# Five blocks finished by plain transposes, their last feature from sums, and their squares behind the exponentials

## The chip, the cores and the metric

The kernel runs on one core of one Trainium2 chip. The metric is the time of one execution on the device, in microseconds (us); less is better. Three runs of the kernel before are shown by their median. One more execution was taken with the hardware profiler, and all rows below come from it. Engines: PE is TensorE, PEld its weight loads, DVE VectorE, ACT ScalarE, POOL GpSimd, SP the engine that issues most DMAs.

## The reference

```python
x, adj           # (4096, 128) fp32; (4096, 4096) of 0 and 1, sparse, ones on the diagonal
y = norm(x, axis=-1, keepdims=True)
A = x @ x.T / (y @ y.T) * b
A = exp(tanh(A / 8.0) * 8.0) * adj
A = A / sum(A, axis=-1, keepdims=True)
out = layernorm(x + (A @ x) @ W.T + bias)        # over the 128 features, eps 1e-5
```

## The kernel before

The 4096 nodes form 8 blocks of 512, and a block 4 chunks of 128. The cosines are symmetric, so the kernel computes each of them once, for 36 **units** (a, k) with k <= a. A unit computes 512x512 cosines into the PSUM tile `S` (cosines, L954: 12 matmuls of fp16 high and low parts, 3 for each chunk, the last 6 of them after a wait for the mask of the unit before, `s_mD`). ScalarE applies tanh and exp in two halves (L530, L532). VectorE multiplies with the adjacency tile (masked_X L784, masked_D L793, two halves each; a diagonal unit has only D). The masked tile is aggregated with the values `v` into the PSUM tiles `accD` (for block a) and, turned, `accX` (for block k). Both use splits of the masked tile into fp16 high and low parts. For D, GpSimd makes them (high L427, low L434), in some units ScalarE the second high half (L554). For X there are two ways: "turned" units are transposed on TensorE into the PSUM tile `TZ` (turned, L976: `nc.tensor.transpose` of fp32 chunks, four calls for each k) and split by ScalarE (L539) and VectorE (low_X, L799). "Queued" units (`QUEUED`, 28, 30 and 32 among them) are split by ScalarE (high_queued, L547) and GpSimd (L417), and turned by two DMAs that SP issues. Each aggregate is added into `acc` by VectorE (add_X L811, add_D L816).

Every engine has its own in-order program, a loop over **steps** g. In step g ScalarE and VectorE work on the exponentials and masks of unit g and on the parts of unit g-1. TensorE makes the cosines of g, then (in a finishing step) the finish of a block, then the matmuls of g-1 and g-2. Units 27 to 34 are (7, 0) to (7, 7), unit 35 is (6, 6). Engines meet by semaphores only.

**Values and sums.** The weights are centred over the output features, so the 128 features of a value sum to zero. Only F = 127 of them are aggregated; row F of the aggregate is the sum of the weights A instead. `acc` holds features (and that sum) by nodes, and has to be turned back.

**The finish.** `FINISH` gives steps 30 to 35 the blocks `ORDER[0..5]` = 0, 1, 2, 3, 4, 5. finish(n) (L1068) turns a block into `TZ` by four fp32 matmuls with the matrix `restore` (128x129): the unit matrix for 127 features, scaled by `grow`, a column of -1 that makes the last feature as minus the sum of the others, and a column for the sum of A. finish waits for the block's last add (`s_acc`) and for the residual before (`s_y`). VectorE's residual(n) takes the reciprocals of the sums (L824) and makes y = TZ * reciprocal + x in four operations (L828); `xrow`, in which y is written over x, holds x minus its mean plus bias by then. ScalarE's variance(n) (L567) squares y with an accumulated sum in four operations, each followed by a read of the accumulator. Then come the standard deviation, for five blocks at once (deviation, L572), its reciprocal (L833), the product (GpSimd L466, for one block ScalarE L626) and the store. Blocks 5 (n = `LATE`) and 7 and 6 are finished after all others, block 6 by chunks (L1078, L1080).

The order of work that the change touches: on ScalarE in a finishing step g both halves of the exponentials, then the copies of unit g-1 and g, then `variance(FINISH[g])` at the end of the step; on VectorE add_X, add_D, residual, then the masks and low parts; on TensorE cosines(g), finish, and the rest.

Other helpers: `squaresP` holds GpSimd's squares of x for the norms, read for the last time in step 1 (L713). `f` is the scale of the values and `grow` its inverse.

Of the kernel before, what the change touches and what calls it, by code (L numbers as in the profile page):

```python
# [5 lines left out]
def adj_attention_layernorm(nc, x, xt, adj, wt, bias, b, out):  # L6
    fp32 = mybir.dt.float32
    fp16 = mybir.dt.float16
    ALU = mybir.AluOpType
    ACT = mybir.ActivationFunctionType  # L10
    AX = mybir.AxisListType

    P, NC, D = x.shape
    C = 4
    B = C * P
    NB = NC // C
    F = D - 1
# [8 lines left out]
    with ctx:  # L26
        def sb(name, shape, dt=fp32):
            return ctx.enter_context(nc.sbuf_tensor(name, shape, dt))
# [4 lines left out]
        def sem(name):  # L33
            return ctx.enter_context(nc.semaphore(name))

        xrow = sb("xrow", [P, NC, D])
# [8 lines left out]
        acc = sb("acc", [P, NC, P])  # L45
# [7 lines left out]
        ident = sb("ident", [P, P])  # L53
# [9 lines left out]
        f = sb("f", [P, 1])  # L63
# [10 lines left out]
        rs = sb("rs", [P, NC])  # L74
        var = sb("var", [P, NC])
# [4 lines left out]
        warm = sb("warm", [P, 5])  # L80
        junk = sb("junk", [P, C, D])
        squares = sb("squares", [P, C, D])
        squaresP = sb("squaresP", [P, 3 * C, D])
        bits = sb("bits", [P, NC], mybir.dt.int32)
        near = sb("near", [P, NC])
        step = sb("step", [P, NC])
        norm = sb("norm", [P, NC])
        gmax = sb("gmax", [P, 1])
        y = xrow

        S = pb("S", [P, C, B])
        TZ = pb("TZ", [P, 2, B])
# [63 lines left out]
        s_fT = sem("s_fT")  # L156
        s_rs = sem("s_rs")
        s_y = sem("s_y")
        s_ssy = sem("s_ssy")
        s_std = sem("s_std")  # L160
        s_rstd = sem("s_rstd")
# [102 lines left out]
        def block_of(J):  # L264
            return slice(C * J, C * J + C)
# [3 lines left out]

        def bc(t, J, n):  # L270
            return t[:, block_of(J)].unsqueeze(2).to_broadcast([P, C, n])

        def final_of(n):
            return TZ[:, :, 0:2 * (D + 2)].rearrange("p a (c n) -> p a c n", c=2)
# [195 lines left out]
        def _(act):  # L470
# [56 lines left out]
            def exponentials(t, h):  # L527
                half = S[:, 2 * h:2 * h + 2, :]
                act.wait_ge(s_S, 2 * t.g + h + 1)
                nc.scalar.activation(half, half, ACT.Tanh, scale=scale[:, :]).then_inc(s_tanh, 1)  # L530
                act.wait_ge(s_tanh, 2 * t.g + h + 1)
                nc.scalar.activation(half, half, ACT.Exp, scale=8.0).then_inc(s_E, 1)  # L532
# [30 lines left out]
            def variance(n):  # L563
                for c in range(C):
                    m = C * ORDER[n] + c
                    act.wait_ge(s_y, C * n + c + 1)
                    done = nc.scalar.activation(junk[:, c, :], y[:, m, :], ACT.Square, accum_out=var[:, m:m + 1])  # L567
                done.then_inc(s_ssy, 1)

            def deviation(chunks, n):  # L570
                act.wait_ge(s_ssy, n)
                nc.scalar.activation(std[:, chunks], var[:, chunks], ACT.Sqrt, scale=1.0 / D, bias=epsc[:, :]) \  # L572
                    .then_inc(s_std, 1)

# [3 lines left out]
            for g in range(UNITS):  # L578
                t, p1 = units[g], unit(g - 1)
                for h in range(2):  # L580
                    if g not in FINISH or h == 0:
                        exponentials(t, h)
                    if g in FINISH and h == 0:
                        exponentials(t, 1)
                    if t.queued and h == 1:
                        high_queued(t, 0)
                    if p1 is not None and p1.turned:
                        high_X(p1, h)
                    if t.queued and h == 1:
                        high_queued(t, 1)  # L590
                        high_D(t)
                    if g in PREP and g > 1 and h == 0:
                        J = PREP[g]
                        operand(J, TZ[:, 0, :])
                        value_high(J, by_chunk(TZ[:, 1, :]))
                        if J == LASTBLOCK:
                            value_whole(J, TZ[:, 1, :].rearrange("p (c n) -> p c n", n=D))
                if g == 0:
                    value(0, TZ[:, 0, :])
                if g == 1:  # L600
                    value(1, TZ[:, 1, :])
                    operand(2, TZ[:, 0, :])
                    value(2, TZ[:, 1, :])
                if g == 2:
                    for J in range(3):
                        value_high(J, v[J][:, :, 0:F])
                if g == UNITS - 1:
                    table_of(ACT.Sqrt, 4)
                if g in MEAN:
                    mean(MEAN.index(g))  # L610
                if g in FINISH and FINISH[g] < LATE:
                    variance(FINISH[g])
            def variance_of_chunk(c):
                m = C * LASTBLOCK + c
                act.wait_ge(s_yC, c + 1)
# [27 lines left out]
        def _(dve):  # L643
# [169 lines left out]
            def add_D(t):  # L813
                part = flat(acc[:, block_of(t.a), :])
                dve.wait_ge(s_aggD, t.g + 1)
                nc.vector.tensor_copy(part, accD[:, :]).then_inc(s_acc, 1)  # L816

            def residual(n):
                K = ORDER[n]
                sums = final_of(n)[:, :, :, D]  # L820
                if n == 0:
                    dve.wait_ge(s_xc, NB)
                dve.wait_ge(s_fT, n + 1)
                nc.vector.reciprocal(rs[:, block_of(K)].rearrange("p (a c) -> p a c", a=2), sums).then_inc(s_rs, 1)  # L824
                dve.wait_ge(s_rs, n + 1)
                for c in range(C):
                    m = C * K + c
                    nc.vector.scalar_tensor_tensor(y[:, m, :], final_of(n)[:, c // 2, c % 2, 0:D], rs[:, m:m + 1],  # L828
                                                   xrow[:, m, :], ALU.mult, ALU.add).then_inc(s_y, 1)
# [8 lines left out]
            for g in range(STEPS):  # L838
                t, p1, p2, p3 = unit(g), unit(g - 1), unit(g - 2), unit(g - 3)
                if p3 is not None and p3.pair and not p3.late and g < UNITS:  # L840
                    add_X(p3)
                if g == UNITS:
                    reciprocal_of_std(slice(0, C * LATE), 1)
                if p2 is not None and p2.closes and 0 < p2.g < UNITS - 1:
                    add_D(p2)
                if g in FINISH:
                    residual(FINISH[g])
                for h in range(2):
                    if t is not None and t.pair and (g not in FINISH or h == 0):
                        masked_X(t, h)  # L850
                    if t is not None:
                        masked_D(t, h)
                    if g == 2 and h == 1:
                        common_scale()
                    if g == UNITS - 1 and h == 0:
                        add_X(p2)
                    if g in FINISH and h == 0 and t.pair:
                        masked_X(t, 1)
                    if p3 is not None and p3.late and h == 1:
                        add_X(p3)  # L860
                    if p1 is not None and p1.turned:
                        low_X(p1, h)
                    if g in PREP and g > 1 and h == 0:
                        operand(PREP[g], TZ[:, 0, :])
                        value_low(PREP[g], by_chunk(TZ[:, 1, :]))
                    if g == 0 and h == 0:
                        sums_of_squares(3)
                if g == 0:
                    largest_weight()
                    sums_of_squares(4)  # L870
                if g == 1:
                    operand(2, TZ[:, 0, :])
                    add_D(units[0])
                    rest_of_norms()
                    largest_norm()
                if g == 2:
                    for J in range(3):
                        value_low(J, v[J][:, :, 0:F])
                    restored()
# [28 lines left out]
        def _(pe):  # L908
# [146 lines left out]
            def finish(n):  # L1055
                K = ORDER[n]
                pe.wait_ge(s_acc, last_add[K] + 1)
                if n:
                    pe.wait_ge(s_y, C * n)
                if n == 0:  # L1060
                    pe.wait_ge(s_restore, 1)
                if n < 6:
                    pe.wait_ge(s_LX, banks_read(LAST + 1 + n))
                if n == 0:
                    pe.wait_ge(s_lo, NB)
                    pe.wait_ge(s_vL, NB)
                for c in range(C):
                    done = nc.tensor.matmul(final_of(n)[:, c // 2, c % 2, 0:D + 1], acc[:, C * K + c, :],  # L1068
                                            restore[:, :], start=True, stop=True)
                done.then_inc(s_fT, 1)  # L1070
# [96 lines left out]
```

## Time and profile before

| | us |
|---|---|
| median of 3 runs | 333.92 |
| lowest, highest | 331.94, 334.12 |
| the profiled execution | 333.4 |
| its span, first to last instruction | 331.7 |
| TensorE busy | 318.3 (96%) |
| GpSimd busy | 277.7 (84%) |
| ScalarE busy | 255.8 (77%) |
| VectorE busy | 246.1 (74%) |

The span is from the first to the last instruction; what lies between it and the execution's time is outside the trace. A busy share is an average over the span. A matmul of 512 columns is shown with 0.38 us, but matmuls are pipelined, and the next one starts 0.216 us later; the chain of waits counts them by these distances. Likewise VectorE's and ScalarE's instructions overlap a little with the next one. Idle time is shown in brackets before an instruction, with what ended it. Steps 30 to 35 take the time from about 265 us on, and the tail begins at about 322 us.

### The profile page before, as it was taken

The numbers are of one execution on the slowest core, as the hardware profiler recorded it, in microseconds if no ns is written. First come the engines' busy times: TensorE is split into PE (matmuls) and PEld (weight loads), VectorE is DVE, ScalarE is ACT, GpSimd is POOL, SyncE is SP. The second block draws the span as 40 slices with busy tenths as digits, with TensorE's granted clock in tenths as the row PEclk, the third lists the DMA queues.
The fourth block names the chain that finished last, engine by engine and source line by source line (L and its number), as shares of the span: only waits on it lengthen the run. The fifth ranks groups of instructions, "written<-read, shape, count | busy, mean of one in ns | idle before, by whom it ended". The sixth has DMA issues, their size and how long they took to land.

```text
span 331.7 us, 4809 instructions
## 1 busy us (share of the span) xinstructions
PE 318.3 (96%) x1646; PEld 172.0 (52%) x1646; DVE 246.1 (74%) x363; ACT 255.8 (77%) x428; POOL 277.7 (84%) x200
## 2 busy tenths in 40 slices
PE   6979999999999999999999999899999999999994
PEld 5545554555455445545555554455545465464564
DVE  4799987679557875579767478776978677786766
ACT  6767978668966978787879669776959569688595
POOL 2551179988999999999999999999999959788745
PEclk9999999999999999999999999999999999999998
DMA  7999863897399379998579998699999997933006
GB/s 221 410 414 417 361 252 65 254 408 321 63 275 419 67 157 407 240 419 317 141 208 392 183 426 297 121 392 232 354 252 355 298 379 204 285 87 73 2 2 253
DMA packets 63480, 86.43 MB, mean 261 GB/s; under 512 B 51552, under 2 KB 52320, under 8 KB 55264
## 3 DMA queue, kind: packets, MB, share of 16 engines
q1 hardware_dynamic: 63312, 86.06, 79.3%
q8 instruction: 13, 0.21, 0.2%
q14 instruction: 11, 0.09, 0.1%
q10 hardware_dynamic: 144, 0.07, 0.1%
HBM read 71.43 MB, written 2.10 MB: 222 GB/s over the span
## 4 chain that ended last, share of the span: by engine, by line
PE 53%; POOL 23%; ACT 11%; DVE 7%; issue 5%; POOLq 0%; ACTq 0%
PE S L954 14%; POOL DL L434 12%; PE TZ L976 5%; POOL DH L427 5%; PE accD L1011 4%; PE accX L1029 4%; PE accX L1030 4%; PE accD L1003 4%; PE accX L1040 4%; PE accD L1005 4%; POOL XSL L417 4%; ACT S L530 3%; DVE M L793 3%; PE accD L989 3%; ACT S L532 3%
## 5 line engine op out<-in xcount | busy, mean ns | idle before, releaser
L434 POOL TENSOR_TENSOR DL<-M,DH 128x1024 f16<-128x1024 f32 x64 | 135.9, 2132 | 3.2
L530 ACT ACTIVATE S<-S,scale 128x1024 f32<-128x1024 f32 x72 | 78.5, 1090 | 48.7 <-PE S L954 46.6
L784 DVE SCALAR_TENSOR_TENSOR M<-S,M 128x1024 f32<-128x1024 f32 x56 | 68.3, 1220 | 49.3 <-ACT S L532 49.1
L793 DVE SCALAR_TENSOR_TENSOR M<-S,M 128x1024 f32<-128x1024 f32 x72 | 87.6, 1216 | 12.0 <-ACT S L532 12.0
L532 ACT ACTIVATE S<-S 128x1024 f32<-128x1024 f32 x72 | 72.6, 1008 | 2.3
L427 POOL CAST DH<-M 128x1024 f16<-128x1024 f32 x52 | 53.9, 1037 | 16.1 <-DVE M L793 15.9
L954 PE MATMUL S<-xhi 128*128 128x512 f16 x140 | 53.2, 380 | 4.1 <-DVE M L793 3.8
L417 POOL TENSOR_TENSOR XSL<-M,XSH 128x1024 f16<-128x1024 f32 x24 | 51.3, 2136 | 3.9 <-ACT XSH L547 3.8
L954 PE MATMUL S<-xlo,xhi 128*128 128x512 f16 x140 | 53.1, 379 | 0.0
L954 PE MATMUL S<-xhi,xlo 128*128 128x512 f16 x140 | 53.1, 379 | 0.0
L1003 PE MATMUL accD<-DH,vH 128*128 128x512 f16 x128 | 48.6, 379 | 1.8 <-POOL DH L427 1.8
L1005 PE MATMUL accD<-DH,vL 128*128 128x512 f16 x128 | 48.5, 379 | 0.0
L539 ACT ACTIVATE XH<-TZ 128x512 f16<-128x512 f32 x64 | 34.7, 596 | 15.7 <-PE TZ L976 15.7
L799 DVE TENSOR_TENSOR XL<-TZ,XH 128x512 f16<-128x512 f32 x64 | 41.0, 683 | 2.3 <-ACT XH L539 2.1
L1029 PE MATMUL accX<-XH,vH 128*128 128x512 f16 x112 | 42.4, 379 | 0.0
L1030 PE MATMUL accX<-XH,vL 128*128 128x512 f16 x112 | 42.4, 379 | 0.0
L976 PE MATMUL TZ<-ident,M 128*128 128x128 f32 x256 | 33.4, 273 | 0.0
L976 PEld LDWEIGHTS TZ<-ident,M 128*128 128x128 f32 x256 | 29.8, 141 | 6.5 <-issue 0.6
L1011 PE MATMUL accD<-DL,vH 128*128 128x512 f16 x128 | 32.8, 379 | 0.0
L1040 PE MATMUL accX<-XL,vH 128*128 128x512 f16 x112 | 28.7, 379 | 0.0
L954 PEld LDWEIGHTS S<-xhi 128*128 128x128 f16 x140 | 13.7, 98 | 24.3 <-DVE M L793 10.4
L547 ACT ACTIVATE XSH<-M 128x1024 f16<-128x1024 f32 x24 | 25.3, 1054 | 0.0
(128 smaller groups left out, 357.9 us busy)
## 6 DMA issues: line engine op xcount, KB each, us to landing
M<-in_adj SPq DMA_DIRECT2D x64, 1024.0 KB, 8.2
xrow<-in_x SPq DMA_DIRECT2D x8, 256.0 KB, 7.8
xT<-in_xt SPq DMA_DIRECT2D x8, 256.0 KB, 7.3
out<-xrow SPq DMA_DIRECT2D x7, 256.0 KB, 2.1
XH<-XSH SPq DMA_TRANSPOSE x12, 5.1
XL<-XSL SPq DMA_TRANSPOSE x12, 4.3
out<-xrow SPq DMA_DIRECT2D x3, 64.0 KB, 1.9
wrow<-in_wt SPq DMA_DIRECT2D x1, 64.0 KB, 3.6
```

Of the source, the lines that this page charges most:

```text
L417: nc.gpsimd.tensor_tensor(XSL[:, part, :], M[slot(t.tileX)][:, part, :], XSH[:, part, :], ALU.subtract).then_inc(s_XSL, 1)
L427: nc.gpsimd.tensor_copy(DH[t.d % 2][:, part, :], M[slot(t.tileD)][:, part, :]).then_inc(s_HDP, 1)
L434: nc.gpsimd.tensor_tensor(DL[t.d % 2][:, part, :], M[slot(t.tileD)][:, part, :], DH[t.d % 2][:, part, :], ALU.subtract).then_inc(s_LD, 1)
L530: nc.scalar.activation(half, half, ACT.Tanh, scale=scale[:, :]).then_inc(s_tanh, 1)
L532: nc.scalar.activation(half, half, ACT.Exp, scale=8.0).then_inc(s_E, 1)
L784: nc.vector.scalar_tensor_tensor(tile, S[:, part, :], PSCALE, tile, ALU.mult, ALU.mult) \
L793: nc.vector.scalar_tensor_tensor(tile, S[:, part, :], PSCALE, tile, ALU.mult, ALU.mult) \
L954: done = nc.tensor.matmul(S[:, c, :], left[:, C * t.k + c, :], flat(right[:, block_of(t.a), :]), start=n == 0, stop=n == 2)
L976: done = nc.tensor.transpose(TZ[:, k % 2, P * c:P * c + P], M[slot(t.tileX)][:, c, P * k:P * k + P], ident[:, :])
L1003: nc.tensor.matmul(accD[:, :], vH[:, m, :], DH[t.d % 2][:, c, :], start=t.opens and c == 0, stop=False)
L1005: nc.tensor.matmul(accD[:, :], vL[:, m, :], DH[t.d % 2][:, c, :], start=False, stop=False)
L1029: nc.tensor.matmul(accX[:, :], vH[:, m, :], right, start=i == 0, stop=False)
```

## The change

Five of the eight blocks (n = 0 to 4) are turned by `nc.tensor.transpose` with `ident` into the first bank of `TZ`, not by `restore`. A new function turned_residual takes their part on VectorE: it scales the sum of A by `f`, takes the reciprocal, and makes 127 features of y in four operations, each of which also writes the sum of its 127 results into `total`. ScalarE squares 127 features for them. In step 35, ahead of residual(5), last_features makes the square of `total`, feature 127 as minus `total` for the 20 chunks at once, and adds the square to `var`. The deviation waits for that (`s_rest`). ScalarE's variance(n) for n < `LATE` is issued in the same step as before, but behind the exponentials and ahead of the copies. `squaresP` becomes a part of `acc` (blocks 4 to 6).

```diff
-        squaresP = sb("squaresP", [P, 3 * C, D])
+        total = sb("total", [P, NC])
+        totalsq = sb("totalsq", [P, NC])
+        rowsum = sb("rowsum", [P, NC])
         y = xrow
+        squaresP = acc[:, 4 * C:7 * C, :]
...
+        def turned_of(n):
+            return TZ[:, 0, :].rearrange("p (c n) -> p c n", n=P)
...
                 for c in range(C):
                     m = C * ORDER[n] + c
                     act.wait_ge(s_y, C * n + c + 1)
-                    done = nc.scalar.activation(junk[:, c, :], y[:, m, :], ACT.Square, accum_out=var[:, m:m + 1])
+                    width = F if n < LATE else D
+                    done = nc.scalar.activation(junk[:, c, 0:width], y[:, m, 0:width], ACT.Square,
+                                                accum_out=var[:, m:m + 1])
                 done.then_inc(s_ssy, 1)
 
             def deviation(chunks, n):
                 act.wait_ge(s_ssy, n)
+                if n == LATE:
+                    act.wait_ge(s_rest, 3)
...
                     if g in FINISH and h == 0:
                         exponentials(t, 1)
+                        if FINISH[g] < LATE:
+                            variance(FINISH[g])
...
-                if g in FINISH and FINISH[g] < LATE:
-                    variance(FINISH[g])
...
+            def turned_residual(n):
+                K = ORDER[n]
+                rows = block_of(K)
+                if n == 0:
+                    dve.wait_ge(s_xc, NB)
+                dve.wait_ge(s_fT, n + 1)
+                nc.vector.tensor_scalar(rowsum[:, rows], turned_of(n)[:, :, F], f[:, 0:1], None, ALU.mult) \
+                    .then_inc(s_scaled, 1)
+                dve.wait_ge(s_scaled, n + 1)
+                nc.vector.reciprocal(rs[:, rows], rowsum[:, rows]).then_inc(s_rs, 1)
+                dve.wait_ge(s_rs, n + 1)
+                for c in range(C):
+                    m = C * K + c
+                    nc.vector.scalar_tensor_tensor(y[:, m, 0:F], turned_of(n)[:, c, 0:F], rs[:, m:m + 1],
+                                                   xrow[:, m, 0:F], ALU.mult, ALU.add,
+                                                   accum_out=total[:, m:m + 1]).then_inc(s_y, 1)
+
+            def last_features():
+                chunks = slice(0, C * LATE)
+                dve.wait_ge(s_y, C * LATE)
+                nc.vector.tensor_tensor(totalsq[:, chunks], total[:, chunks], total[:, chunks], ALU.mult).then_inc(s_rest, 1)
+                nc.vector.tensor_scalar(y[:, chunks, F:D], total[:, chunks].unsqueeze(2), -1.0, None, ALU.mult) \
+                    .then_inc(s_rest, 1)
+                dve.wait_ge(s_rest, 2)
+                dve.wait_ge(s_ssy, LATE)
+                nc.vector.tensor_tensor(var[:, chunks], var[:, chunks], totalsq[:, chunks], ALU.add).then_inc(s_rest, 1)
...
-                if g in FINISH:
+                if g in FINISH and FINISH[g] < LATE:
+                    turned_residual(FINISH[g])
+                elif g in FINISH:
+                    last_features()
                     residual(FINISH[g])
...
-                if n == 0:
+                if n == LATE:
                     pe.wait_ge(s_restore, 1)
...
                 for c in range(C):
+                    if n < LATE:
+                        done = nc.tensor.transpose(turned_of(n)[:, c, :], acc[:, C * K + c, :], ident[:, :])
+                        continue
                     done = nc.tensor.matmul(final_of(n)[:, c // 2, c % 2, 0:D + 1], acc[:, C * K + c, :],
                                             restore[:, :], start=True, stop=True)
```

## Rows read from the trace of the kernel before

**Rows 1.** The page, busy time by engine: busy us (share of the span) xinstructions.

```profile
PE 318.3 (96%) x1646; PEld 172.0 (52%) x1646; DVE 246.1 (74%) x363; ACT 255.8 (77%) x428; POOL 277.7 (84%) x200
```

**Rows 2.** Windows of steps 30 to 35: length, busy per engine, granted clock, DMA.

```profile
265.60:276.20 10.60, 10.60 (x62) 6.47 (x61) 8.90 (x14) 8.06 (x11) 7.00 (x5) 1.00 0.98 393
276.20:284.20 8.00, 7.58 (x40) 3.75 (x38) 5.90 (x10) 6.91 (x22) 7.23 (x5) 1.00 0.68 117
...
295.80:304.00 8.20, 7.73 (x40) 3.89 (x38) 5.96 (x10) 7.10 (x22) 7.43 (x5) 1.00 0.56 106
...
315.70:321.80 6.10, 6.10 (x33) 3.34 (x33) 4.45 (x9) 6.01 (x14) 1.33 (x2) 1.00 0.01 3
```

**Rows 3.** Timeline of TensorE, cosines(32): start, length, instruction [idle before].

```profile
283.40 0.38 PE L954 MATMUL S<-xhi,xlo 128*128 128x512 f16 x1
...
284.28 0.39 PE L954 MATMUL S<-xhi 128*128 128x512 f16 x1 [0.50 <-DVE M L793]
```

**Rows 4.** The chain of waits in order of time: start, length, what.

```profile
263.42 2.59 PE S L954 x12
266.01 0.89 PE TZ L1068 x8
...
270.35 0.87 PE TZ L976 x8
...
276.40 1.16 ACT junk L567 x8
```

**Rows 5.** Timeline of ScalarE, steps 30 and 31.

```profile
270.89 1.08 ACT L539 ACTIVATE XH<-TZ 128x512 f16<-128x512 f32 x2 [1.97 <-PE TZ L976]
...
273.43 1.08 ACT L539 ACTIVATE XH<-TZ 128x512 f16<-128x512 f32 x2 [0.51 <-PE TZ L976]
```

**Rows 6.** Timeline of VectorE, steps 30 and 31.

```profile
267.01 0.18 DVE L824 RECIPROCAL rs<-TZ 128x4 f32<-128x4 f32 x1 [2.65 <-PE TZ L1068]
267.23 1.13 DVE L828 SCALAR_TENSOR_TENSOR xrow<-TZ,rs,xrow 128x128 f32<-128x128 f32 x4
268.27 1.22 DVE L784 SCALAR_TENSOR_TENSOR M<-S,M 128x1024 f32<-128x1024 f32 x1
...
272.85 1.22 DVE L793 SCALAR_TENSOR_TENSOR M<-S,M 128x1024 f32<-128x1024 f32 x1
274.06 1.29 DVE L799 TENSOR_TENSOR XL<-TZ,XH 128x512 f16<-128x512 f32 x2
275.26 0.68 DVE L811 TENSOR_TENSOR acc<-accX,acc 128x512 f32<-128x512 f32 x1
277.35 0.18 DVE L824 RECIPROCAL rs<-TZ 128x4 f32<-128x4 f32 x1 [1.40 <-PE TZ L1068]
...
279.61 1.23 DVE L784 SCALAR_TENSOR_TENSOR M<-S,M 128x1024 f32<-128x1024 f32 x1 [0.92 <-ACT S L532]
...
283.01 1.22 DVE L793 SCALAR_TENSOR_TENSOR M<-S,M 128x1024 f32<-128x1024 f32 x1
```

**Rows 7.** Timeline of TensorE's weight loads at finish(1).

```profile
276.04 1.08 PEld L1068 LDWEIGHTS TZ<-restore,acc 128*128 128x128 f32 x8
```

**Rows 8.** VectorE's multiply with a sum: timeline at the start, then the group of L680.

```profile
3.80 0.29 DVE L689 CUSTOM_DVE_ANT_0 squares<-xrow 128x128 f32<-128x128 f32 x1 [2.87 <-DMA xrow<-in_x]
4.01 0.08 DVE L689 DVE_READ_ACCUMULATOR2_ANT ssq<- 128x1 f32 x1
4.01 0.29 DVE L689 CUSTOM_DVE_ANT_0 squares<-xrow 128x128 f32<-128x128 f32 x1
...
15.66 1.11 DVE L680 CUSTOM_DVE_ANT_0 squares<-xrow 128x128 f32<-128x128 f32 x1
...
L680 DVE CUSTOM_DVE_ANT_0 squares<-xrow 128x128 f32<-128x128 f32 x8 | 4.4, 598 | 0.0
```

**Rows 9.** Timeline: GpSimd in step 32, VectorE in step 35.

```profile
285.29 1.04 POOL L427 CAST DH<-M 128x1024 f16<-128x1024 f32 x1
...
316.83 0.18 DVE L824 RECIPROCAL rs<-TZ 128x4 f32<-128x4 f32 x1 [1.40 <-PE TZ L1068]
```

More of the change, by code:

```diff
@@ L158, in adj_attention_layernorm @@
         s_y = sem("s_y")
+        s_rest = sem("s_rest")
+        s_scaled = sem("s_scaled")
         s_ssy = sem("s_ssy")
@@ L820, in residual @@
                 sums = final_of(n)[:, :, :, D]
-                if n == 0:
-                    dve.wait_ge(s_xc, NB)
                 dve.wait_ge(s_fT, n + 1)
@@ L1059, in finish @@
                     pe.wait_ge(s_y, C * n)
-                if n == 0:
+                if n == LATE:
                     pe.wait_ge(s_restore, 1)
```

## The prediction

> **What bounds the kernel now.** The page's shares came first: TensorE is busy for 96% of the span, so work taken off it counts wherever it never waits, and a wait taken off it counts only where there is one [rows 1]. The change acts on steps 30 to 35, so I read that stretch next by windows: TensorE is full in the last step, but in the windows of steps 31 and 33 it is busy for 7.58 of 8.00 us and 7.73 of 8.20 us, and the granted clock is 1.00 throughout [rows 2]. TensorE's timeline shows what is missing: in cosines(32) the seventh matmul starts 0.88 us after the sixth, where twelve run through in 2.59 us, 0.216 us each; 0.66 us is lost [rows 3, 4], and again in cosines(34), whose window lacks as much. The releaser is VectorE's second masked_D of the step before, which ends at 284.23 [rows 6].
>
> The chain of waits says why this mask is late: it runs through TensorE until 273.4, then over ScalarE's copies, then over the squares of block 0 (1.16 us, eight pieces), and from there over the exponentials and the masks of step 31 [rows 4]. VectorE stands idle for 0.92 us before the first mask because the exponential isn't ready [rows 6]. So there are two prices in this stretch: TensorE's own work, and one late mask per round (steps 30 and 31 are one round, 32 and 33 the other).
>
> **Transposes on TensorE.** A finish by `restore` takes 0.89 us for 8 pieces, two for each of its four matmuls; 8 plain transposes take 0.87 us, one piece each [rows 4]. Four of them take 0.435 us, so each finish is shorter by 0.455 us, five times: 2.28 us. Blocks 5 and 6 and the last chunks keep `restore` and their price. The stationary operand is fp32 128x128 both times, so I take the price of the existing transposes; from above it is bounded by today's 0.89 us (gain zero).
>
> **Squares behind the exponentials.** variance(0) leaves the place between DH's copy and tanh of step 31; the same for variance(2) and step 33. In its new place, behind exponentials(30), ScalarE has 1.97 us idle before it copies XH, and 1.16 us fits [rows 5]. variance(1) and variance(3) stay where they are in effect, since steps 31 and 33 have no copies behind the exponentials. variance(4) moves from ahead of step 35's exponentials to the idle time before XH in step 34. Nothing is late for lack of it: its reader is the deviation after step 35. If the cover went, XH would wait, and with it TensorE's low_X, by up to 1.16 us.
>
> **Residual on VectorE.** One small PSUM operation is added ahead of the reciprocal: 0.21 us by the distance from the present reciprocal to what follows (267.01 to 267.23) [rows 6]. The four multiply-adds now also hand out their sums. No row shows this form. The nearest is the multiply with a sum at the start: one starts at 3.80, its accumulator read of 0.08 us at 4.01, and the next multiply at 4.01 too, so the read costs nothing [rows 8]. So I take zero for the read; the near bound is 0.08 us each, 0.32 us a block, if it runs in series. The far bound is row L680 of the same operation, 598 ns a piece against 0.29 us at 3.80: 0.31 us each, while GpSimd was at work [rows 8]. Below nothing isn't possible, as nothing is taken from these four.
>
> **last_features** is three operations on 20 columns, some 0.2 us each by the small operation above, 0.65 us in all. They stand before residual(5), where VectorE idles 1.40 us for TensorE [rows 9], and variance(4) is then long done. Cost nothing. If that cover went, residual(5), the last features and the deviation would be later by 0.65 us. Squares on 127 columns and `squaresP` inside `acc` cost nothing: blocks 4 to 6 of `acc` are first written in step 16, and the last reader of `squaresP` works in step 1. No DMA and no queue is moved.
>
> **The sum for round one** (times of the old trace in brackets):
> - After finish(0) TensorE is 0.455 early. VectorE starts its residual 0.46 early, spends 0.21 more, and is 0.25 early through three masks, the low parts and the fourth mask (272.85). The last low parts had waited 0.08 for ScalarE (274.06 instead of 272.85 + 1.13), whose copy now comes 0.46 early; so they and add_X(28) are 0.33 early [rows 5, 6].
> - finish(1) needs that add_X: it ends at 275.94 and the weight load for finish(1) starts at 276.04 [rows 6, 7]. With about 0.05 us of signal in between (as from the mask's end at 284.23 to the matmul at 284.28) there is 0.05 us of slack, so TensorE goes into finish(1) 0.38 early instead of 0.455, and leaves it 0.84 early.
> - ScalarE: XH's second copies wait for TensorE (273.43) and come 0.46 early; without the squares' 1.16 us tanh and both exponentials of step 31 come 1.62 early [rows 4, 5]. VectorE: residual(1) starts at 276.51 (277.35) and ends 0.42 + 1.04 later, at 277.97; the first mask starts there (279.61), 1.64 early, just behind its exponential (279.58 - 1.62 = 277.96), and the last mask ends at 282.59 (284.23).
> - TensorE is ready for the second half of cosines(32) at 283.62 - 0.84 = 282.78, after the mask. The stall of 0.66 is gone: 284.28 becomes 282.78, a gain of 1.50.
>
> **Round two** repeats the pattern at the same distances (its rows are those of round one some 20 us later): 0.455 for finish(2) less the 0.05 to 0.08 at the add, 0.455 for finish(3), 0.66 for the stall, 1.50 again. **Step 34** gives 0.455 for finish(4). The rest is TensorE's own pace to its end, and the tail is unchanged. Sum: 1.50 + 1.50 + 0.46 = 3.5 us, the cap being 2.28 + 1.32 = 3.6 us.
>
> What is late next: VectorE's add before finish(1), and GpSimd's DH. Its second half copy of unit 31 ends at 286.33, moves 1.15 us with the masks and ScalarE's copies, to 285.2, and is needed in the third chunk of high_D, four matmuls behind the finish: 284.28 + 6 * 0.216 + 0.89 + 4 * 0.216 = 287.33 in the old trace, less 1.96, 285.37 [rows 9]. There is 0.2 us left. If it binds, it costs tenths.
>
> The profiled execution took 333.4 us for a span of 331.7; less 3.5 it is 329.9. It lies 0.5 us under the median of 333.92, which itself would become 330.4. I forecast 330.2 us, between the two.
>
> **Rivals.**
> - *The accumulator read runs in series* (0.08 us each). VectorE is then 0.07 late after residual(0), and with the slacks of 0.08 and 0.05 finish(1) starts only 0.06 early. residual(1) starts at 276.83 and ends at 278.61, and the last mask ends at 283.23: gain 1.00 in place of 1.50. Round two is some 1.1 by the same steps, step 34 0.46, in all 2.55 us: 330.9 us by the profiled execution, 331.1 us on my scale. For it: reads have records of their own. Against: the 0.21 us distance [rows 8].
> - *The transposes of `acc` don't get the price of those of M*, or TensorE's gain is taken by the add or by DH. Then only the stalls go, 1.3 us: 332.4 us. Against it: same shape, type and identity operand.
> - *The other side: the multiply-adds with a sum are slow beside GpSimd*, as L680's were. Each 0.1 us more on one costs 0.8 us in a round, since both residuals of the round lie on the chain to the last mask; with x more a piece the kernel is slower by 2 * (8x - 1.64) - 0.46. It decides from x = 0.24 us on; at 0.31 us it is 1.2 us slower, 334.9 us; past 1% it needs some 0.47 us, and the longest of L680 had 1.11 us in place of 0.28 [rows 8]. Against it: today's form reads PSUM and SBUF and takes 0.26 us apiece while GpSimd works [rows 6].
> - *The clock.* In the windows with finishes and plain transposes together the granted clock is 1.00, the 2.4 GHz level, so I count no loss [rows 2]. Were it at 1.2 GHz for the length of one such window, 8 us of TensorE's work would take 8 more, and the end would be 4.5 us later than before: 338 us. The Trainium skill, "TensorE: Matmul & The Clock Gate", Part 4 (PE-mode transpose), says that transposes don't count as a busy TensorE in the way matmuls do, which speaks against this change; the window of step 30, with its 16 transposes beside the matmuls, doesn't bear it out [rows 2].
>
> **How the numbers follow.** Forecast 0.53, serial accumulator 0.21, stalls only 0.12, slow multiply-adds 0.08, clock 0.02, anything unseen 0.04. A change of 1% (3.3 us) is about what a measurement of this kernel can tell from none; its three runs spread from 331.94 to 334.12. My sum lies on that very line: 330.58 is 1% under the median. Of the forecast case nearly seven in ten come out under it (0.36), of the serial case, by the scatter of the runs, a quarter (0.05), and hardly any of the others (0.01): 0.42 faster. Slower by 1% needs over 337.3 us: part of the slow case (0.02), the clock (0.02), the unseen (0.02): 0.06. The rest, 0.52, is within 1%. The range goes from 329.0 (the cap of 3.6 and a run 0.8 under the profiled one) to 332.8 (stalls only, with half a microsecond of scatter); outside it lie the slow case, the clock, and the edges of the others, under 2 in 10.
>
> **What would show it.** In the changed trace: finishes of 4 pieces in 0.43 us; seventh matmuls of cosines(32) and (34) behind the sixth by 0.22 us; no squares between DH's copy and tanh; VectorE's four multiply-adds in 1.04 us and the accumulator reads inside; GpSimd's DH just ahead of high_D; last_features inside idle time. I am wrong if a pause on TensorE turns up before finish(1), finish(3) or high_D, or if the multiply-adds pass 0.35 us apiece.

## The result

The changed kernel took 328.94 us (median of five runs, 328.44 to 330.48); the kernel before, now with five runs, 332.55 us (331.94 to 334.12). The ratio is 0.9885, 95% interval 0.9847 to 0.9924. So the changed kernel is faster, by 1.15%. Whether by more than 1%, the case that had a chance of 0.42, stays open: the interval reaches from 0.8% to 1.5%. The median is 1.3 us below the forecast of 330.2 and 0.06 us below the lower end of the range (329.0 to 332.8). The gain that I had summed was 3.5 us. The medians give 3.6, a later pair of medians 3.2, and the two traces 3.4 from the start of finish(0) to the end. So the mechanism held, with a gain near the one summed, and the time on which the sum was put did not. Both are shown below.

**The profile after.** The page's busy times (compare [rows 1]: TensorE had 318.3 us):

```profile
PE 315.9 (96%) x1626; PEld 169.4 (52%) x1626; DVE 248.9 (76%) x391; ACT 256.2 (78%) x428; POOL 277.6 (84%) x200
```

TensorE is down by 2.4 us, where five times 0.455 is 2.28; VectorE is up by 2.8. The timeline of TensorE in round one (L1109 is the finish by plain transposes, L1016 the transposes of masked tiles, L994 the cosines):

```profile
266.35 0.60 PE L1109 MATMUL TZ<-ident,acc 128*128 128x128 f32 x4
266.79 0.38 PE L1043 MATMUL accD<-DH,vH 128*128 128x512 f16 x1
...
272.84 1.17 PE L1016 MATMUL TZ<-ident,M 128*128 128x128 f32 x8
273.84 0.38 PE L994 MATMUL S<-xhi 128*128 128x512 f16 x1
...
276.43 0.60 PE L1109 MATMUL TZ<-ident,acc 128*128 128x128 f32 x4
...
283.13 0.38 PE L994 MATMUL S<-xhi,xlo 128*128 128x512 f16 x1
283.35 0.38 PE L994 MATMUL S<-xhi 128*128 128x512 f16 x1
```

A finish has 4 pieces in 0.44 us. The seventh matmul of cosines(32) follows the sixth by 0.22 us, where it was 0.88 [rows 3]: the stall is gone. A new small one is in the group of eight transposes at 272.84, which takes 1.00 us to the next row and not 0.87 [rows 4].

ScalarE's timeline in step 30 and at the start of step 31. The squares (L576) stand behind the exponentials, XH still waits for TensorE, and tanh (L538) follows DH's copy (L562) at once [rows 5]:

```profile
269.34 0.30 ACT L576 ACTIVATE junk<-xrow 128x127 f32<-128x127 f32 x1
...
270.94 1.09 ACT L547 ACTIVATE XH<-TZ 128x512 f16<-128x512 f32 x2 [0.34 <-PE TZ L1016]
...
275.49 1.05 ACT L562 ACTIVATE DH<-M 128x1024 f16<-128x1024 f32 x1
276.43 1.08 ACT L538 ACTIVATE S<-S,scale 128x1024 f32<-128x1024 f32 x1
```

VectorE's timeline: a turned residual, and the first mask of step 31, which has no idle time before it any more [rows 6]:

```profile
267.06 0.22 DVE L836 TENSOR_SCALAR rowsum<-TZ,f 128x4 f32<-128x4 f32 x1 [2.20 <-PE TZ L1109]
267.32 0.18 DVE L839 RECIPROCAL rs<-rowsum 128x4 f32<-128x4 f32 x1
267.53 0.35 DVE L843 SCALAR_TENSOR_TENSOR xrow<-TZ,rs,xrow 128x127 f32<-128x127 f32 x1
267.80 0.08 DVE L843 DVE_READ_ACCUMULATOR xrow<-TZ,rs,xrow 128x1 f32 x1
267.80 0.35 DVE L843 SCALAR_TENSOR_TENSOR xrow<-TZ,rs,xrow 128x127 f32<-128x127 f32 x1
...
268.62 1.22 DVE L796 SCALAR_TENSOR_TENSOR M<-S,M 128x1024 f32<-128x1024 f32 x1
...
278.63 1.22 DVE L796 SCALAR_TENSOR_TENSOR M<-S,M 128x1024 f32<-128x1024 f32 x1
```

The accumulator's read starts together with the next multiply-add: it costs nothing, as taken. But the small operation takes 0.26 us to the next one and not 0.21, and the four multiply-adds 1.09 us and not 1.04.

Three rows of the view "who waited for whom", of TensorE's weight loads from 262 to 322 us (total, times, longest). They are what is late next:

```profile
PEld S L994 <- DVE M L805: 0.6, 2, 0.3
...
PEld TZ L1016 <- DVE XL L811: 0.4, 2, 0.2
PEld TZ L1109 <- DVE acc L823: 0.3, 2, 0.2
```

**A measure that repeats.** Executions of one kernel differ by a microsecond and more, so I split the span in three: the time to the start of finish(0), the *stage* from there to the start of finish(5) on TensorE, and the tail to the last instruction. The rows are the first finish and the sixth on TensorE's timeline, here of the kernel before and then finish(5) of the changed one (its finish(0) is at 266.35 above):

```profile
265.85 1.05 PE L1068 MATMUL TZ<-restore,acc 128*128 128x129 f32 x8
...
315.74 1.05 PE L1068 MATMUL TZ<-restore,acc 128*128 128x129 f32 x8
```

```profile
312.81 1.05 PE L1111 MATMUL TZ<-restore,acc 128*128 128x129 f32 x8
```

Spans are read to 0.1 us, so a tail is known to 0.05.

| kernel | to finish(0) | stage | tail | span |
|---|---|---|---|---|
| before | 265.85 | 49.89 | 15.96 | 331.7 |
| changed | 266.35 | 46.46 | 15.99 | 328.8 |
| changed, again | 265.51 | 46.47 | 15.92 | 327.9 |
| squares only | 266.33 | 48.55 | 15.92 | 330.8 |
| transposes only | 264.66 | 48.62 | 15.92 | 329.2 |
| features swapped | 265.74 | 46.46 | 15.90 | 328.1 |
| six blocks | 264.98 | 46.45 | 16.37 | 327.8 |
| features behind the residual | 265.43 | 46.46 | 16.11 | 328.0 |
| no squares | 264.85 | 46.46 | 15.89 | 327.2 |
| no scaling | 266.08 | 46.28 | 15.94 | 328.3 |
| one more multiply-add | 265.85 | 47.41 | 15.94 | 329.2 |
| six blocks, features on ScalarE | 266.47 | 46.47 | 15.56 | 328.5 |

### The profile page after: what moved, and what is told of

It is laid out like the page before. It is cut to its first block, busy times and chain, and to the rows that moved or that the text cites. A ratio compares the mean times of both kernels' runs of the same rounds, so it can differ in the third digit from the quotient of the medians.

```text
span 328.8 us, 4800 instructions
## 1 busy us (share of the span) xinstructions
PE 315.9 (96%) x1626; PEld 169.4 (52%) x1626; DVE 248.9 (76%) x391; ACT 256.2 (78%) x428; POOL 277.6 (84%) x200
## 4 chain that ended last, share of the span: by engine, by line
PE 50%; POOL 23%; DVE 9%; ACT 6%; issue 5%; DMA 4%; SPq 2%; POOLq 0%; DVEq 0%; ACTq 0%
PE S L994 14%; POOL DL L442 12%; PE accX L1070 5%; PE accX L1069 5%; PE accD L1051 5%; POOL DH L435 5%; PE accD L1043 5%; PE TZ L1016 5%; PE accD L1045 5%; PE accX L1080 4%; DMA M<-in_adj 4%; DVE M L805 4%; POOL XSL L425 4%; ACT S L538 2%; ACT S L540 2%
## 5 line engine op out<-in xcount | busy, mean ns | idle before, releaser
L538 ACT ACTIVATE S<-S,scale 128x1024 f32<-128x1024 f32 x72 | 78.5, 1090 | 51.1 <-PE S L994 48.9
L994 PE MATMUL S<-xhi 128*128 128x512 f16 x140 | 53.2, 380 | 3.0 <-DVE M L805 2.9
L994 PE MATMUL S<-xlo,xhi 128*128 128x512 f16 x140 | 53.1, 379 | 0.0
L994 PE MATMUL S<-xhi,xlo 128*128 128x512 f16 x140 | 53.1, 379 | 0.0
L1045 PE MATMUL accD<-DH,vL 128*128 128x512 f16 x128 | 48.5, 379 | 0.0
L811 DVE TENSOR_TENSOR XL<-TZ,XH 128x512 f16<-128x512 f32 x64 | 41.0, 682 | 1.9 <-ACT XH L547 1.8
L1016 PE MATMUL TZ<-ident,M 128*128 128x128 f32 x256 | 33.6, 274 | 0.0
L1016 PEld LDWEIGHTS TZ<-ident,M 128*128 128x128 f32 x256 | 29.7, 141 | 6.7 <-issue 0.6
L994 PEld LDWEIGHTS S<-xhi 128*128 128x128 f16 x140 | 13.7, 98 | 22.4 <-DVE M L805 8.8
```

The source lines that it names most:

```text
L994: done = nc.tensor.matmul(S[:, c, :], left[:, C * t.k + c, :], flat(right[:, block_of(t.a), :]), start=n == 0, stop=n == 2)
L1016: done = nc.tensor.transpose(TZ[:, k % 2, P * c:P * c + P], M[slot(t.tileX)][:, c, P * k:P * k + P], ident[:, :])
L1045: nc.tensor.matmul(accD[:, :], vL[:, m, :], DH[t.d % 2][:, c, :], start=False, stop=False)
```

## The experiments

**One part alone.** The kernel before with the squares in their new place (the edit of `variance` in the change and nothing else), and the changed kernel with the squares put back:

```diff
                     if g in FINISH and h == 0:
                         exponentials(t, 1)
-                        if FINISH[g] < LATE:
-                            variance(FINISH[g])
...
                 if g in MEAN:
                     mean(MEAN.index(g))
+                if g in FINISH and FINISH[g] < LATE:
+                    variance(FINISH[g])
```

> The kernel before with one part of the change alone: the squares of blocks 0 to 4 behind the exponentials. All blocks are still finished by restore. Measure: the stage from the start of finish(0) to the start of finish(5) on TensorE, 49.89 us before and 46.46 us with the whole change. Mine (a late mask that stops TensorE's stream once in each round): the masks come 0.92 us earlier, the stall of 0.66 us goes twice, the stage is 48.57 us and the time 1.3 us less. TensorE alone decides (no stall of worth): 49.9 us. If the squares carried the whole gain: 46.5 us.

> The changed kernel with the squares put back ahead of the next step's exponentials; plain transposes, sums and last features stay. Mine (not additive): in each round TensorE is up to 0.84 us early at the second half of the cosines, but the mask comes only 0.46 us earlier, so the stall grows to about 1.04 us and a round gives 0.46; with step 34 the stage is 49.89 - 1.38 = 48.5 us. Rival (the parts add up): five finishes give their 2.28 us here too, the stage is 47.6 us. If the two parts alone give 1.3 and 1.4 us, 0.7 to 0.8 us of the whole gain of 3.43 exist only with both.

Measured: squares only, stage 48.55 us (expected 48.57), ratio to the kernel before 0.9967 (0.9938 to 0.9995). Transposes only, stage 48.62 us (expected 48.5), ratio 0.9958 (0.9935 to 0.9981). Alone they give 1.34 and 1.27 us, together 3.43: 0.82 us exist only with both. The row of VectorE that decides with the transposes only is the first mask of step 31. It waits longer for the exponential than in the kernel before (0.92 [rows 6]), and TensorE waits longer for the last mask, 1.5 us in two waits in the view of waits:

```profile
278.05 1.22 DVE L796 SCALAR_TENSOR_TENSOR M<-S,M 128x1024 f32<-128x1024 f32 x1 [1.02 <-ACT S L540]
```

```profile
PE S L994 <- DVE M L805: 1.5, 2, 0.8
```

By the timeline of TensorE the seventh matmul of cosines(32) starts 1.14 us behind the sixth (0.88 before), so 0.92 us is lost there, for an expected 1.04. A further 0.14 us is lost in the same group of eight transposes as in the changed kernel, and 0.14 us ahead of cosines(32); neither was in the expectation.

With the squares only, the same mask follows the residual without idle time:

```profile
278.05 1.13 DVE L828 SCALAR_TENSOR_TENSOR xrow<-TZ,rs,xrow 128x128 f32<-128x128 f32 x4
279.09 1.21 DVE L784 SCALAR_TENSOR_TENSOR M<-S,M 128x1024 f32<-128x1024 f32 x1
```

The rival, that the parts add up (47.6 us), falls: a part of what the shorter finishes gain is given back at the mask, which still waits for ScalarE, and ahead of it.

**The changed kernel again.**

> The changed kernel once more, unaltered, on the chip of the two partial ones. The stage should be 46.46 us within 0.05 us. On the scatter: mine is that executions differ before finish(0), in code that all these kernels share (265.85 us before, 266.35 us after), and hardly behind it, so that span less start of finish(0) is 62.4 us again for the changed kernel, whatever the time is. Rival: the scatter comes from the stage or the tail; then these differ by about a microsecond between profiles. The ratio to the kernel before: 0.989 by the sum of 3.5 us, 0.985 or less if my sum was too small.

Measured: stage 46.47 us; from the start of finish(0) to the end 62.39 us (62.45 in the first trace); median 329.52 us, ratio 0.9885 (0.9853 to 0.9918), against 332.71 us for 23 runs of the kernel before. This second median lies inside the range. The traced executions differ ahead of finish(0), by up to 1.8 us in the table, and that difference is there by 24 us already. The last mask of VectorE in step 1, before and with the transposes only:

```profile
24.12 1.21 DVE L793 SCALAR_TENSOR_TENSOR M<-S,M 128x1024 f32<-128x1024 f32 x1
```

```profile
23.04 1.22 DVE L805 SCALAR_TENSOR_TENSOR M<-S,M 128x1024 f32<-128x1024 f32 x1
```

Up to finish(0) it is 241.73 us from the one and 241.62 from the other. In all twelve traces this mask starts between 23.04 and 24.84 us, and the way from it to finish(0) is 241.57 to 241.78 us. In the two traces of the changed kernel it starts at 24.71 and 23.94, on both sides of the 24.12 before. In the first 24 us the loads of the inputs land at different times (x 7.8 us after its issue in the trace of before, 9.2 in the first of the changed kernel, by the median), but which of them shifts the start was not settled.

**The small operations for the last feature.** In the changed kernel, GpSimd's and VectorE's timeline ahead of residual(5) (L861):

```profile
311.68 2.13 POOL L442 TENSOR_TENSOR DL<-M,DH 128x1024 f16<-128x1024 f32 x1
```

```profile
312.42 1.43 DVE L850 TENSOR_TENSOR totalsq<-total 128x20 f32<-128x20 f32 x1
313.77 0.17 DVE L851 TENSOR_SCALAR xrow<-total 128x20 f32<-128x20 f32 x1
313.98 0.18 DVE L855 TENSOR_TENSOR var<-var,totalsq 128x20 f32<-128x20 f32 x1
314.07 0.18 DVE L861 RECIPROCAL rs<-TZ 128x4 f32<-128x4 f32 x1
```

20 columns took 1.43 us and ended with GpSimd's instruction (313.81). Two edits: exchange the first two operations, and put all three behind the residual.

```diff
-                nc.vector.tensor_tensor(totalsq[:, chunks], total[:, chunks], total[:, chunks], ALU.mult).then_inc(s_rest, 1)
                 nc.vector.tensor_scalar(y[:, chunks, F:D], total[:, chunks].unsqueeze(2), -1.0, None, ALU.mult) \
                     .then_inc(s_rest, 1)
+                nc.vector.tensor_tensor(totalsq[:, chunks], total[:, chunks], total[:, chunks], ALU.mult).then_inc(s_rest, 1)
```

```diff
-                    last_features()
                     residual(FINISH[g])
+                    last_features()
```

> The changed kernel with the first two of the three small operations for the last feature exchanged. In the changed kernel the square of 20 columns took 1.43 us, from 312.42 to 313.85, while GpSimd's subtraction ran from 311.68 to 313.81; the two others took 0.17 and 0.18 us. Theory A (any operation of VectorE on SBUF alone waits for GpSimd's subtraction): now the negation, which is first, lasts until GpSimd ends, and the square takes 0.18. Theory B (only one with two SBUF inputs waits): the negation takes 0.17, then the square lasts until GpSimd's end. Theory C (the square is slow in itself): it takes 1.43 us again, and the whole of last_features ends 0.2 us or more after GpSimd. By A and B it ends as before.

> The changed kernel with last_features behind residual(5), not ahead of it; GpSimd has ended its subtraction there. If VectorE's wait is for GpSimd's subtraction, the three operations take 0.17 to 0.18 us each, 0.6 us in all, and residual(5) starts 1.1 us behind the start of finish(5) as in the kernel before (1.09), not 1.26. If instead the first small operation on SBUF alone is slow in itself, it takes 1.4 us here too. The masks of step 35 come 0.4 us later, and the tail grows by up to 0.2 us, as the last mask had some 0.3 us of room before the last chunks.

Swapped, GpSimd's subtraction starts at 311.06 and ends at 313.19, and now the negation is long:

```profile
311.80 1.44 DVE L850 TENSOR_SCALAR xrow<-total 128x20 f32<-128x20 f32 x1
313.14 0.17 DVE L852 TENSOR_TENSOR totalsq<-total 128x20 f32<-128x20 f32 x1
```

Behind the residual, with GpSimd idle, neither is:

```profile
312.99 0.18 DVE L861 RECIPROCAL rs<-TZ 128x4 f32<-128x4 f32 x1 [1.41 <-PE TZ L1111]
...
314.25 0.17 DVE L850 TENSOR_TENSOR totalsq<-total 128x20 f32<-128x20 f32 x1
314.33 0.18 DVE L851 TENSOR_SCALAR xrow<-total 128x20 f32<-128x20 f32 x1
```

So the wait is for GpSimd's running instruction (theories B and C fall). Theory A is too wide, though: the reciprocal at 267.32 above is on SBUF alone too and takes 0.18 us while GpSimd subtracts (266.81 to 268.94). The residual starts 1.10 us behind finish(5)'s start, as expected, and the tail is 0.1 us longer, as the expectation had it from the later masks; no run tests that reason by itself. What the wait costs the changed kernel is thus little: 0.17 us at residual(5), nothing in its tail (15.99 and 15.92 against 15.96).

**The cover of the squares, and VectorE's chain.** Three kernels. The first leaves out the squares of the five blocks and the waits for them, and makes `var` from the sums' squares alone. The second leaves out the scaling of the sum. The third has one more multiply-add in each turned residual. The edits of the second and the third:

```diff
-                nc.vector.tensor_scalar(rowsum[:, rows], turned_of(n)[:, :, F], f[:, 0:1], None, ALU.mult) \
-                    .then_inc(s_scaled, 1)
-                dve.wait_ge(s_scaled, n + 1)
-                nc.vector.reciprocal(rs[:, rows], rowsum[:, rows]).then_inc(s_rs, 1)
+                nc.vector.reciprocal(rs[:, rows], turned_of(n)[:, :, F]).then_inc(s_rs, 1)
```

```diff
                 dve.wait_ge(s_rs, n + 1)
+                nc.vector.scalar_tensor_tensor(squares[:, 0, 0:F], turned_of(n)[:, 0, 0:F], rs[:, C * K:C * K + 1],
+                                               xrow[:, C * K, 0:F], ALU.mult, ALU.add)
                 for c in range(C):
```

> The changed kernel without the squares of the five blocks (their variances are made from the sums' squares alone). If the squares are hidden where the change put them: stage 46.46 us again, within 0.05. If they still cost: up to 1.16 us less in each step with queued turning, a stage of 44 to 46 us.

> The changed kernel without the operation that scales the sum of A by f: the reciprocal reads the transposed sum directly, so the aggregates are not scaled back. VectorE's chain is 0.26 us shorter in each residual. Mine: the add ahead of finish(1) and finish(3) is what TensorE now waits for (0.17 us in each round), that wait goes, and the stage is 46.46 - 0.18 or so = 46.28 us, where TensorE is without a pause (49.89 - 5 * 0.455 - 2 * 0.66). If something else (the second masks, ScalarE's copies) stops it in the same place: 46.46 us.

> The changed kernel with one more multiply-add of 127 columns (0.27 us, into a tile that nobody reads) in each of the five turned residuals. Mine, the slope of the prediction's slow case: it lengthens both residuals of a round, and both lie on the chain to the last mask, so a round is 2 * 0.27 less some 0.05 us of room longer, the stage is 46.46 + 0.98 = 47.4 us. Rival: only the wait ahead of finish(1) and finish(3) grows, 0.27 a round, and the stage is 47.0 us. If VectorE has room: 46.46 us.

Measured: 46.46, 46.28 and 47.41 us. The squares are hidden whole. Without the scaling TensorE has no pause left in the stage. But the place was not the one I gave, and 46.28 us is what a stage without pauses takes wherever the pause was. With the scaling, the lost time was in the transposes that wait for VectorE's low parts (L811 in the waits of the changed kernel), and the matmuls of finish(1) followed the cosines without a gap: the weight loads waited for the add, the matmuls didn't. In the waits of the kernel without the scaling that row is gone, and so is the row of the add; the masks are as near as before, and GpSimd's DH now touches the weight loads:

```profile
PEld S L991 <- DVE M L805: 0.6, 2, 0.3
PEld accD L1040 <- POOL DH L435: 0.4, 2, 0.2
```

With one more multiply-add the low parts are late four times, not twice:

```profile
PEld TZ L1018 <- DVE XL L811: 1.3, 4, 0.5
PEld S L996 <- DVE M L805: 1.1, 2, 0.5
```

The stage grew by 0.95 us for 4 * 0.27 = 1.08 us of added work in the two rounds: nearly all of it, as in the slow rival's formula.

**Six blocks.** Two versions that could beat the changed kernel. The first has block 5 finished by plain transposes too, with three more small operations of VectorE in step 36:

```diff
-            def last_features():
-                chunks = slice(0, C * LATE)
-                dve.wait_ge(s_y, C * LATE)
+            def last_features(chunks, n):
+                before = 3 * (n - LATE)
+                dve.wait_ge(s_y, C * n)
...
                     reciprocal_of_std(slice(0, C * LATE), 1)
+                    last_features(block_of(ORDER[LATE]), PLAIN)
...
-                    if n < LATE:
+                    if n < PLAIN:
                         done = nc.tensor.transpose(turned_of(n)[:, c, :], acc[:, C * K + c, :], ident[:, :])
```

> The changed kernel with block 5 (n = 5) finished by plain transposes too; its last feature, the square of its sum and the addition to its variance are three more small operations in step 36, behind the reciprocal for the five blocks and ahead of add_D. Mine: finish(5) is 0.455 us shorter and TensorE's stream goes on, so span less start of finish(0) falls from 62.4 to 61.95 us; the deviation of block 5 comes up to 0.3 us later behind TensorE, which ScalarE's wait of 0.52 us before the squares of the last chunk's block covers. The stage up to finish(5) stays 46.46. Rival: the three operations delay the reciprocals of the last chunks on VectorE, and the end is the same or later (62.4 or more).

Measured: ratio 0.9896 (0.9866 to 0.9927); from finish(0) to the end 62.82 us, 0.4 more than the changed kernel. The rival was right, by the same kind of wait as above. GpSimd's products had just begun, the addition of 4 columns waited for the first of them, add_D and the reciprocals of the last chunks behind it came late, and TensorE stood before finish(6):

```profile
317.50 1.01 DVE L856 TENSOR_TENSOR var<-var,totalsq 128x4 f32<-128x4 f32 x1
318.43 0.68 DVE L829 COPY acc<-accD 128x512 f32<-128x512 f32 x1
```

```profile
319.17 1.16 PE L1112 MATMUL TZ<-restore,acc 128*128 128x129 f32 x8 [0.52 <-DVE acc L829]
```

The second takes these operations off VectorE. ScalarE makes the last feature of all six blocks and squares 128 columns again; last_features, `totalsq` and the wait of the deviation go.

```diff
             def variance(n):
+                if n < PLAIN:
+                    rows = block_of(ORDER[n])
+                    act.wait_ge(s_y, C * n + C)
+                    nc.scalar.activation(y[:, rows, F:D], total[:, rows].unsqueeze(2), ACT.Copy, scale=-1.0) \
+                        .then_inc(s_rest, 1)
+                    act.wait_ge(s_rest, n + 1)
...
-                if g in FINISH and FINISH[g] < LATE:
+                if g in FINISH:
                     turned_residual(FINISH[g])
-                elif g in FINISH:
-                    last_features()
-                    residual(FINISH[g])
```

> Six blocks finished by plain transposes, and no small operation of VectorE left that reads and writes SBUF alone: for each of the six blocks ScalarE makes feature 127 as minus the sum (one activation on 4 columns, some 0.2 us) ahead of its squares, which run over 128 columns again; last_features is gone. In step 30 ScalarE had 0.34 us left before XH, so 0.2 fits. Mine: stage 46.46 us as before, finish(5) shorter by 0.455 us, residual(5) 0.63 us behind its start, last mask in time for the last chunks; span less start of finish(0) 61.95 us against 62.4 of the changed kernel and 62.82 of the first version with six blocks. If the 0.2 us on ScalarE or the sixth turned residual stand in TensorE's way: 62.2 us or more.

Measured: stage 46.47 us, from finish(0) to the end 62.03 us (expected 61.95); ratio 0.9876 (0.9851 to 0.9902), median 328.98 us. The negation fits into step 30, and XH isn't later for it:

```profile
269.45 0.20 ACT L575 ACTIVATE xrow<-total 128x4 f32<-128x4 f32 x1
...
271.06 1.09 ACT L547 ACTIVATE XH<-TZ 128x512 f16<-128x512 f32 x2
```

By the trace it is 0.4 us better than the changed kernel; the ratios can't tell the two apart. It beats the kernel before.

## Why the prediction was right and where it was wrong

The gain was right in its two causes and close in its size; the step that turned it into a time failed, and is the last point here.

- **Transposes:** predicted 0.435 us for four, measured 0.44. Right.
- **Squares:** right in place and cover. The kernel without them has the same stage.
- **Residual:** the read of the accumulator costs nothing, right. The size was off: the scaling costs 0.26 us, not 0.21, and a multiply-add with a sum 0.27 us, not 0.26. Together 0.30 us were added, not 0.21 (1.56 us from the first operation to the first mask, 1.26 before [rows 6]), so VectorE was 0.15 us early in step 30, not 0.25 (first mask 2.27 us behind the start of finish(0), 2.42 before [rows 6]).
- **What is late next:** the step named the add ahead of finish(1); the time was lost ahead of it, in the transposes waiting for the low parts (0.13 us in round one, 0.06 in round two). The rows of the changed kernel show the place, and in the kernel without the scaling the pause is gone. I had worked out the add's margin and had not written down that of the low parts. GpSimd's DH, the other candidate, ended at 285.63, 0.3 us ahead of the matmul that needs it, and held nothing up.
- **Rounds:** from the start of finish(0) to the seventh matmul of cosines(32) 17.00 us after 18.43, a gain of 1.43 for a predicted 1.50. The whole stage gained 3.43 us for 3.46, as round two lost less than round one.
- **last_features** was costed at 0.65 us in idle time. It took 1.74 us (312.42 to 314.16) because its first operation waited for GpSimd; the cover of 1.40 us [rows 9] was used up, and only the slack of residual(5) kept the cost at nothing. The Trainium skill, "SBUF — State Buffer", section "Who interferes with whom", says that a VectorE operation with two SBUF inputs contends with a GpSimd instruction that reads SBUF, that a tensor_scalar can run in a mode that takes both ports, and that then the one that came second is fully blocked until the first ends. The traces agree (1.43, 1.44 and 1.01 us in place of 0.17), though no view shows in which mode the negation ran. Row L680 in [rows 8], 1.11 us in place of 0.29 beside a multiply of GpSimd (15.54 to 16.63), had shown such a wait; I used that row for the multiply-adds, whose other input is in PSUM, and not for these. That this miss cost nothing is luck: the prediction had not priced that slack.
- **Rivals:** the serial read and the slow multiply-adds fell with the rows of the residual; the slope of the slow case was right (0.95 us for one more piece). Stalls only fell with the stage: the squares alone, which take the stalls away, give 1.34 us of the 3.43. The granted clock stayed at 1.00 in every window of the stage, so the rule of the Trainium skill, "TensorE: Matmul & The Clock Gate", Part 4, on transposes had no effect here.
- **The step that failed is where the sum was put on a time.** The prediction took 333.4 us (the profiled execution) and 333.92 us (the median of three runs), took 3.5 off and forecast 330.2 "between the two". In a later set of 23 runs the kernel before has a median of 332.71 us, in two others of 11 runs 332.53 and 332.59, so my base was 0.7 to 1.4 us high. 332.71 less 3.46 is 329.25, and the changed kernel's medians are 328.94 and 329.52. The lower end of the range has the same fault: a run 0.8 us under the profiled one is 332.6, an ordinary run and not a low one. One of the three runs shown, 331.94, was 1.5 us under the profiled one; less 3.46 that is 328.5, which would have held the result. That the first median fell outside by 0.06 us and the second did not is chance; that they are 1.3 and 0.7 us under the forecast comes mostly from the base. In the twelve traces the scatter lies in the first 24 us, and the stage and the tail of a kernel repeat. An estimate from that: with the same stage and tail, a run of 332.71 us would reach finish(0) 0.7 us before the profiled one of 333.4. Why the start varies stays open, and where the time of the longest runs lies (up to 335.94 us) too, as none of them was traced.

## What to carry to other kernels

When an engine's stream both has work to lose and waits once in a while for a slower chain, price the two together: removing work alone moves the wait, removing the wait alone leaves the work, and here 0.82 of 3.43 us came only with both. Put a predicted gain on the lowest and the highest of the runs shown, not on one profile. Look for a landmark in the trace behind which executions repeat (here the stage, to 0.02 us over seven traces); it tells tenths that medians can't. Before placing even the smallest VectorE operation with SBUF inputs alone, look at what GpSimd is running at that time.

## What the runs showed of the hardware

A VectorE tensor_tensor or tensor_scalar of 4 or 20 columns whose operands are all in SBUF lasted until GpSimd's running instruction ended (1.43, 1.44, 1.01 us), and 0.17 us with GpSimd idle. A reciprocal of 4 columns in SBUF (0.18 us) and multiply-adds that read PSUM and SBUF (0.35 us) did not wait beside a GpSimd subtraction of the same form (266.81 to 268.94 in the changed kernel). Behind a multiply-add of 127 columns that also hands out its sum the next one starts 0.27 us later, and the accumulator read of 0.08 us starts together with it. Four fp32 transposes of 128x128 took 0.44 us where four fp32 matmuls of 129 columns took 0.89, and the granted clock stayed at 1.00 from 284.6 to 294.6 us with 20 such transposes among the matmuls.
